# Who applies the second normalisation of a graph, and when TensorE turns its rows

**Trace summary.** The page is one execution under the profiler, slowest core; times in us unless marked ns, Lnnn a source line. Parts: engine busy times, 40 slices in busy tenths (PEclk is TensorE's granted clock), DMA queues, the critical chain, the costliest instruction groups (busy, mean ns, idle before and its releaser), DMA issues. The chain is left out here.

```text
span 1460.9 us, 38262 instructions
## 1 busy us (share of the span) xinstructions
PE 1379.8 (94%) x9726; PEld 1250.2 (86%) x9727; DVE 1175.4 (80%) x3608; ACT 1037.6 (71%) x2134; POOL 950.1 (65%) x1075
## 2 busy tenths in 40 slices
PE   6999999999999999999999997599999999999991
PEld 5988888888888888888888886499999999999991
DVE  5889989989989988988988887677778766776671
ACT  4677777777777777777777776477777777777770
POOL 3435555656656556646655656588888888888886
PEclk9999999999999999999999998699999999999996
DMA  7534344434434444433433432498888898888875
GB/s 240 209 110 143 129 135 143 131 135 140 135 131 139 139 131 132 146 131 126 152 129 120 160 104 89 141 173 152 148 147 152 137 148 145 145 143 141 139 108 63
DMA packets 146292, 203.11 MB, mean 139 GB/s; under 512 B 14326, under 2 KB 103305, under 8 KB 146249
## 3 DMA queue, kind: packets, MB, share of 16 engines
q0 software_dynamic: 52560, 75.73, 29.2%
q1 hardware_dynamic: 93508, 126.77, 28.4%
q10 hardware_dynamic: 182, 0.15, 0.1%
HBM read 110.12 MB, written 92.48 MB: 139 GB/s over the span
## 5 line engine op out<-in xcount | busy, mean ns | idle before, releaser
L1366 POOL DMA_INDIRECT out_rows<-y,token x270 | 425.2, 1575 | 93.7 <-issue 44.5
L436 POOL DMA_INDIRECT rows_dram<-rows,slot x256 | 261.0, 1019 | 105.6 <-issue 104.1
L402 POOL TENSOR_SCALAR var_eps<-mv 128x4 f32<-128x4 f32 x64 | 12.5, 195 | 252.5 <-DVE x L923 157.1
L1501 PE MATMUL bank<-xT_hi,now 128*128 128x256 f32 x540 | 164.1, 304 | 2.9 <-DVE xT_lo L1464 2.9
L511 ACT ACTIVATE qk_hi<-bank,bias_qkv 128x512 fp32r<-128x512 f32 x128 | 88.1, 688 | 105.1 <-PE bank L1079 105.1
L1503 PE MATMUL bank<-xT_hi,now 128*128 128x256 f32 x540 | 152.7, 283 | 0.0
L1501 PE MATMUL bank<-w_hi,h_hi 128*128 x540 | 152.5, 282 | 0.0
L1502 PE MATMUL bank<-xT_lo,now 128*128 128x256 f32 x540 | 152.2, 282 | 0.0
L1502 PE MATMUL bank<-w_lo,h_hi 128*128 x540 | 152.1, 282 | 0.0
L1503 PE MATMUL bank<-w_hi,h_lo 128*128 x540 | 151.7, 281 | 0.0
L1077 PE MATMUL bank<-v_hi,w_hi 128*128 128x256 f32 x512 | 148.9, 291 | 0.0
(11 more groups left out here) (229 smaller groups left out, 4821.3 us busy)
## 6 DMA issues: line engine op xcount, KB each, us to landing
xrow<-rows_dram SPq DMA_DIRECT2D x135, 272.0 KB, 3.4
adj_t<-in_adj SPq DMA_DIRECT2D x32, 1024.0 KB, 5.9
x_norm<-in_x SPq DMA_DIRECT2D x32, 512.0 KB, 3.9
x_res<-in_x SPq DMA_DIRECT2D x32, 512.0 KB
out_rows<-x SPq DMA_DIRECT2D x32, 512.0 KB, 2.9
out_rows<-y,token POOLq DMA_INDIRECT x270
w_lo<-in_L_ffn_w SPq DMA_DIRECT2D x16, 256.0 KB, 5.6
rows_dram<-rows,slot POOLq DMA_INDIRECT x256, 2.4
```

What stands on the lines that cost most here:

```text
L436: pool.indirect_dma_start(rows_dram, bass.IndirectOffsetOnAxis(ap=slot[:, q, k, t:t + 1], axis=0), rows[:, q, t, :], None).then_inc(scatte ...
L1366: pool.indirect_dma_start(out, bass.IndirectOffsetOnAxis(ap=token[:, s, t:t + 1], axis=0), y[:, s, t, :], None, compute_op=ALU.add).then_i ...
L1501: pe.matmul(dst, a_hi, b_hi, start=start, stop=False)
```

**Starting point.**

| quantity | value |
|---|---|
| time, median of 3 | 1462.36 us (1461.82 to 1463.18) |
| profiled execution, its own time | 1462.59 us |
| span of its profile | 1460.9 us |
| busy: PE, DVE, ACT, POOL | 1379.8, 1175.4, 1037.6, 950.1 us |
| mean granted TensorE clock | 0.979 of full speed |

**Computes.**

```python
x = x + gnn(layernorm(x))      # 32 graphs of 512 nodes, 256 features, masked softmax attention
x = x + moe(layernorm(x))      # 8 experts, the best 2 for each token, gelu

def layernorm(x):
    return (x - mean(x)) / sqrt(var(x) + 1e-5)
```

**Change tried.** The four tiles of `rows` are written by four ScalarE activations (Identity with scale and bias) in place of four GpSimd instructions; they stand behind the copy of the fourth transposed probability tile. TensorE's transposes of `rows` stand behind the third attention group instead of the second, but for the last graph. ScalarE's `norm`, which it calls, is unchanged and is also what applies the first normalisation.

```diff
--- before.py
+++ after.py
@@ -411,15 +411,6 @@
                     if n == "2":
                         pool.tensor_scalar(rstd_plus[:], rstd[n][:], 1.0, 1.0, ALU.mult, ALU.add).then_inc(plus_ready, 1)
 
-                def apply2(g, q, pair):
-                    pool.wait_ge(rstd_ready["2"], g + 1)
-                    if not early(g, 1):
-                        wait_apart(pool, scattered[q], rows_of(q, pair))
-                    for t in range(T):
-                        i = pool.tensor_scalar(rows[:, q, t, 0:D], x1[:, q, t, :], rstd["2"][:, t:t + 1],
-                                               norm_bias["2"][:, t:t + 1], ALU.mult, ALU.add)
-                    i.then_inc(xn2_ready, 1)
-
                 def write_ids(g, q, pair):
                     if not early(g, 1):
                         wait_apart(pool, scattered[q], rows_of(q, pair))
@@ -450,7 +441,6 @@
                     wait_apart(pool, shift_ready, 4 * g + 4)
                     if not first:
                         root("2", g - 1, xn2_ready)
-                        apply2(g - 1, q, pair)
                         write_ids(g - 1, q, pair)
                     if last:
                         scatter(g - 2, 1 - q)
@@ -564,6 +554,7 @@
                             xnT(g + 1, c)
                     probT(3)
                     if not first:
+                        apply2(g - 1, q, pair)
                         route_in(g - 1)
                     if last:
                         route_logits(g - 1)
@@ -579,6 +570,13 @@
                     qk(g + 1, 3)
                     for c in range(C):
                         vT(g + 1, c)
+
+                def apply2(g, q, pair):
+
+                    act.wait_ge(rstd_ready["2"], g + 1)
+                    if not early(g, 1):
+                        act.wait_ge(scattered[q], rows_of(q, pair))
+                    norm("2", rows[:, q], x1[:, q]).then_inc(xn2_ready, 1)
 
                 def base(g, q):
 
@@ -1217,9 +1215,9 @@
                     attend(1)
                     pe.wait_ge(xnT_hi_ready, 2 * g + 4)
                     pe.wait_ge(xnT_lo_ready, 2 * g + 4)
+                    attend(2)
                     if not first:
                         route_in(g - 1, q)
-                    attend(2)
                     attend(3)
                     qk(g + 1, 0)
                     if not first:
```

**Estimate beforehand.** The prediction took TensorE to set the pace in the attention stage, with no gain in steady steps; changes at the end summed to about 1.2 us off 1462.36, hence 1461.2 us, range 1458.0 to 1464.2 us.

**After the run.** New time over old: 0.9967, so close to no change.

The changed kernel takes 1459.43 us, median of 10 runs (1457.45 to 1461.87), beside 1462.91 us (1461.82 to 1467.98) for the kernel before in the same comparison: a ratio of 0.9967, with a 95% interval of 0.9956 to 0.9977. In a second comparison it took 1459.67 us beside 1461.88 us, a ratio of 0.9982 (0.9973 to 0.9991). So it is faster by 0.2 to 0.3%: by the medians 3.5 and 2.2 us, by the ratios 4.8 and 2.6 us. The execution that was profiled first was the slowest of its ten, 1461.87 us with a span of 1460.2 us; its span alone would show a gain of 0.7 us. What the change does has to be read stage by stage.

What follows compares the result with a forecast made beforehand.

Steps and rivals of the forecast that it cites:

- No new wait in the ordinary steps: Steady attention steps: ScalarE's rows ready near 428.1 us, about 0.4 us before TensorE wants them; no new wait.
- Taking work off GpSimd buys nothing in the steps, and the change matters only if TensorE begins to wait: Attention stage: TensorE sets the pace, so 2.18 us a graph off GpSimd gains nothing; only a TensorE wait would matter.
- The end of the stage: Last graph and tail: ScalarE's rows some 1.5 us later, one TensorE wait; last root about 1.5 us earlier; sum about 1.2 us off.
- The rival, 0.3 us more of waiting in 30 steps: Attention steps: ScalarE's rows miss the margin, TensorE waits some 0.3 us in 30 graphs, about 1471 us; slower by over 0.2%: 0.12.

**Why the prediction was near in time and missed half of the gain.**

The main cause first: the kernel gained 2 to 5 us because TensorE asks for the rows one attention group later, which hides a wait of 1.7 to 2.1 us in a single step of 32, and because GpSimd makes the scale and bias of the last graph 1.5 us earlier, which shortens the chain to the experts by 0.9 us. With each part put in alone the kernel took 0.9989 (0.9978 to 1.0000) and 0.9990 (0.9981 to 0.9998) of the time before; with both together and nothing else 0.9985 (0.9976 to 0.9994), beside 0.9982 (0.9973 to 0.9991) for the whole change on the same chip.

The forecast was 1461.2 us, with a range of 1458.0 to 1464.2 that holds the measured 1459.43. It gave 0.72 to a change within 0.2% and 0.16 to a larger gain; the two comparisons, 0.33% and 0.18%, fall on either side of that border. That the range holds the time is in part luck: it is 6.2 us wide, and the larger of the two gains was in no term of the sum. Point by point:

- **No new wait in the ordinary steps.** This held. ScalarE's rows were said to be ready 0.4 us before TensorE wants them; they are ready 0.49 us before. The base of the output was said to end just ahead of ScalarE's next work; 0.20 us is left. Over the 24 steps from 119 to 781 us the two kernels take 661.36 and 661.21 us. The margin is real: with TensorE's old order and ScalarE's rows the kernel took 1491.61 us, 2.0% more than before, because TensorE then waits 0.91 us in each step.
- **Taking work off GpSimd buys nothing in the steps, and the change matters only if TensorE begins to wait.** The first half held for the ordinary steps; the step that failed is the second. It was read from 300 to 500 us, where TensorE is busy for all of 200.00 us, and put for the whole stage. From 800 to 880 us TensorE was busy for 78.32 of 80 us: in one step it already waited, 1.68 us, for rows that GpSimd could not write because the scatters that empty their buffer had landed late. An order that asks later does not only risk new waits, it removes old ones. That step took 29.39 and 29.62 us in two profiles of the kernel before (808.31 to 837.70 and 808.12 to 837.74), 27.93 and 27.56 us in two of the kernel after: 1.76 us less on average, which the sum did not have. With TensorE's new order alone it took 28.21 us, so the order brings some 1.3 us of it; whether the rest goes with GpSimd's relief is not settled by profiles of one kernel that differ by 0.2 to 0.4 us.
- **The end of the stage.** The direction was right and the term was too large. Counted from the last turn of the normalised inputs, TensorE's transposes in the last graph come 1.38 us later (1.5 was said), with the one wait that was forecast, 1.27 us for ScalarE's rows. The last scale and bias come 1.47 us earlier (1.5 was said, and not worked out): GpSimd is done with the scatters ahead of them 2.9 us earlier, but then waits 1.49 us for VectorE's statistics. The 1.2 us of the sum, which does not say how it is made of these, became 0.9 us. The late transposes delay VectorE's routing of that graph too: its running counts are there 1.35 us later, and the last transposes now wait 1.25 us for them; before, they waited 3.37 us for the rows.
- **The rival, 0.3 us more of waiting in 30 steps.** It did not come: the margin of 0.49 us held, and the changed kernel shows no such wait from 119 to 781 us.

With both terms as measured the sum is 1.76 + 0.92 = 2.7 us (the tail, from the last turn of the normalised inputs to the first expert block, took 65.86 and 65.84 us before, 64.99 and 64.88 after). The second comparison gives 0.18% of 1461.88, 2.6 us. The first gives 3.5 us by the medians and 4.8 us by the ratio; the traces of these kernels do not hold the rest of that, and it is left open. TensorE's granted clock moves single executions by more than 1 us. It stands at half, 1.2 GHz, from about 905 us, while TensorE stood idle for 5.49 us from 902.3 us on, and returns to 2.4 GHz at 938.9 or 942.95 us in two executions of the unchanged kernel; from the first expert block to the fourth these took 11.79 and 13.26 us. In the first profile of the changed kernel it returned at 942.64 us although the experts began 3.27 us earlier, and at the fourth block only 0.75 us of the lead was left (942.91 us became 942.16); this is why that execution shows so little. The Trainium skill, in "TensorE: Matmul & The Clock Gate" under "What's actually happening", says that the point at which the clock changes varies by ±500 ns; in these traces it varies by more, 4 us between two runs of one kernel.

A rival worth naming is a shared port. The Trainium skill, in "SBUF — State Buffer" under "SBUF: two separate sides", states that VectorE and GpSimd share a pair of ports that one of them holds for a whole instruction, so that GpSimd's work can hold up some of VectorE's instructions. Whatever it costs, it does not set the pace here: VectorE was busy 179.98 us of 200 before and 180.03 us after, and the kernel with TensorE's new order that kept GpSimd's work in all but the last step was as fast within the intervals (0.9985 and 0.9982).

Two things stay open. Why the second scatter of that one step comes 3.19 us behind the first (1.38 us in the group before) is not shown; it does so at the same scatter, the 202nd of 256, in eight profiles of six kernels (3.18 to 3.19 us). And that the last scatters land late because loads run beside them is read from their order in time, not tried. In the kernel before, the first four scatters of that step landed 2.4 to 2.5 us after their issue and the last four, beside the loads of 1.5 MB, after 3.5 to 5.8 us; in the group before it only the last two went out beside loads, and they landed after 4.2 and 4.3 us.

**What to carry to other kernels.**

Look for the waits of the pacing engine over the whole stage, step by step, and not in one sample of it: a single odd step can hold all that a change of order can gain. When work moves to an engine that comes to it later, move its reader as well: here the same move cost 29 us without the later reader and nothing in the ordinary steps with it. In a tail that is one chain, follow a gain to the next input that was almost as late; it takes its share back.

**What the runs showed of the hardware.**

Four ScalarE activations of 128x256 f32 with scale and bias took 2.12 us where four GpSimd instructions took 2.18 us, so the move was no question of speed. An indirect scatter of 128 rows holds GpSimd for 0.96 us, and 0.30 us more pass before the next one starts; its data landed after 2.4 us at the median, and after 3.5 to 5.8 us for the four of one step that went out beside loads of 1.5 MB.
